# Routing scores with the halves of the routing matrix side by side: 16 products of 16 columns for 24 of 8

## What was changed

The two halves of the routing matrix are kept in one tile `m2`, 8 columns of high and 8 of low. Each half of the aggregate is multiplied by all 16 columns, which gives 16 products a group where there were 24, and one product of halves (low by low) that was left out before. The two groups of 8 columns come out side by side in PSUM, and VectorE adds first one, then the other to `s0`; the second addition waits for the first.

```diff
-            ("bcap", [P, PAIRS], F32), ("summing", [128, NE], F32), ("m2_hi", [128, KH, NE], F32R),
-            ("m2_lo", [128, KH, NE], F32R), ("from_idx", [P, NG, J], I32), ("tok_id", [P, NG, J], I32),
+            ("bcap", [P, PAIRS], F32), ("summing", [128, NE], F32), ("m2", [128, KH, 2 * NE], F32R),
+            ("from_idx", [P, NG, J], I32), ("tok_id", [P, NG, J], I32),
...
-                dve.tensor_copy(m2_hi[:, :, :], product).then_inc(m2_split, 1)
+                dve.tensor_copy(m2[:, :, 0:NE], product).then_inc(m2_split, 1)
                 dve.wait_ge(m2_split, 1)
-                dve.tensor_tensor(m2_lo[:, :, :], product, m2_hi[:, :, :].bitcast(F32), ALU.subtract
+                dve.tensor_tensor(m2[:, :, NE:2 * NE], product, m2[:, :, 0:NE].bitcast(F32), ALU.subtract
                                   ).then_inc(m2_split, 1)
...
             def sum_score(g):
                 dve.wait_ge(c_scm, g + 1)
-                dve.tensor_tensor(score[:, :, :], s0[:, g, :, :], SC[0:P, 0:J * NE].rearrange("p (j e) -> p j e", j=J),
-                                  ALU.add).then_inc(c_score, 1)
+                both = SC[0:P, 0:J * 2 * NE].rearrange("p (j v e) -> p j v e", j=J, v=2)
+                dve.tensor_tensor(score[:, :, :], s0[:, g, :, :], both[:, :, 0, :], ALU.add).then_inc(c_half, 1)
+                dve.wait_ge(c_half, g + 1)
+                dve.tensor_tensor(score[:, :, :], score[:, :, :], both[:, :, 1, :], ALU.add).then_inc(c_score, 1)
...
                 for j in range(J):
                     rows = slice(P * j, P * (j + 1))
                     for m in range(KH):
-                        last = product(SC[0:P, NE * j:NE * (j + 1)],
-                                       (aggt_hi[:, g % 2, m, rows], aggt_lo[:, g % 2, m, rows]),
-                                       (m2_hi[:, m, :], m2_lo[:, m, :]), m == 0, m == KH - 1)
+                        for n, left in enumerate((aggt_hi, aggt_lo)):
+                            last = pe.matmul(SC[0:P, 2 * NE * j:2 * NE * (j + 1)], left[:, g % 2, m, rows], m2[:, m, :],
+                                             start=m == 0 and n == 0, stop=m == KH - 1 and n == 1,
+                                             skip_group_check=True)
                 last.then_inc(c_scm, 1)
```

More of the change, by code:

```diff
@@ L105, in build @@
         (att_bc, stat, mv, var, rstd, nbias, tok_st, tok_c, s0, sig, neg_half, pos_half, rmsw, tie, pair_mask,
-         tri, not_before, ones, base, bcap, summing, m2_hi, m2_lo, from_idx, tok_id, score, rank, sel, slot,
+         tri, not_before, ones, base, bcap, summing, m2, from_idx, tok_id, score, rank, sel, slot,
          t_col, dup_mask, dup_rest, scat_idx, row_of_edge, idx_now, row_now, atb) = run_of(
@@ L266, in build @@
         c_bn, c_aggr, c_var, c_rstd, c_nb = sem("c_bn"), sem("c_aggr"), sem("c_var"), sem("c_rstd"), sem("c_nb")
+        c_half = sem("c_half")
         c_score, c_route, c_oh = sem("c_score"), sem("c_route"), sem("c_oh")
```

## The program it belongs to

```python
# x: (10000, 1024); 5000 edges; HID = 256; 8 experts, top 2
edge_index = jnp.stack([src, dst])
x = x + gnn(_layernorm(x), edge_index, rms_w, W_down, Wl, Wr, att, W_up)   # ends in: out @ W_up
xn = _layernorm(x)
scores = jnp.einsum('bnd,ed->bne', xn, expert_tokens)     # routing scores, 8 a token
_, topk_idx = jax.lax.top_k(scores, 2)
for i in range(8):
    w = jnp.mean(topk_idx == i)                           # per token
    outputs = outputs + expert_mlp(xn, i) * w             # W1, W2, W3 with gelu
return x + outputs
```

## Baseline

| what | figure |
|---|---|
| time, median of 3 runs | 1845.0 us |
| span of the profiled execution | 1843.7 us |
| pass over groups, about | 784 to 1167 us of the span |
| TensorE products / weight loads busy, whole span | 89% / 69% |
| VectorE busy, whole span | 66% |
| chain that ended last: PE / DMA, whole span | 66% / 18% |
| of it: stores `rows_x<-cx` | 14% |
| GB/s in the slices 783.6 to 829.7, 829.7 to 875.8, 875.8 to 921.9 us | 175, 231, 254 |

### Its profile

One profiled execution on the slowest core, in us unless ns is written; L12 is line 12 of the kernel. 1 busy time (PEld: TensorE's weight loads), 2 busy tenths in 40 slices (PEclk: granted clock), 3 DMA queues, 4 the chain that ended last, 5 costly groups with the idle time before them and its releaser, 6 DMA issues.

```text
span 1843.7 us, 27480 instructions
## 1 busy us (share of the span) xinstructions
PE 1641.3 (89%) x8361; PEld 1266.5 (69%) x8361; DVE 1209.4 (66%) x2315; ACT 729.4 (40%) x1263; POOL 715.3 (39%) x741
## 2 busy tenths in 40 slices
PE   4899999999958667299999999399999999999997
PEld 3788888888844224188887777277777777777775
DVE  4655555555515566568787777567777777777775
ACT  3344445544413228000000000066666666566663
POOL 2211122222228850146555554534444444444432
PEclk9899999999979888788888888699999999999999
DMA  9344444444154442279989889576767667676420
GB/s 236 88 134 134 133 124 119 117 115 125 46 161 121 110 136 65 104 175 231 254 236 248 250 226 247 169 222 207 223 210 219 213 203 211 214 214 191 129 63 14
DMA packets 136558, 305.93 MB, mean 166 GB/s; under 512 B 78543, under 2 KB 80845, under 8 KB 129067
## 3 DMA queue, kind: packets, MB, share of 16 engines
q1 hardware_dynamic: 67001, 175.73, 36.1%
q0 software_dynamic: 66208, 108.34, 19.2%
q10 hardware_dynamic: 3234, 20.48, 3.6%
HBM read 219.78 MB, written 138.85 MB: 195 GB/s over the span
## 4 chain that ended last, share of the span: by engine, by line
PE 66%; DMA 18%; POOL 5%; DVE 4%; issue 3%; SPq 3%; ACT 1%; DVEq 0%; POOLq 0%; ACTq 0%
DMA rows_x<-cx 14%; PE psum L1845 12%; PE psum L1532 12%; PE psum L1534 11%; PE psum L1533 11%; PE psum L1813 6%; PE psum L1557 4%; PE psum L1550 3%; PE psum L1843 3%; POOL xls L620 2%; POOL td L624 2%; PE psum L1699 1%; SPq L424 1%; DMA node_table<-xld 1%; PE psum L1568 1%
## 5 line engine op out<-in xcount | busy, mean ns | idle before, releaser
L1845 PE MATMUL psum<-w_raw,gl 128*128 128x512 f32 x528 | 269.4, 592 | 0.0
L869 ACT ACTIVATE xt_hi<-psum 128x512 fp32r<-128x512 f32 x264 | 150.8, 597 | 239.8 <-PE psum L1813 239.8
L1459 DVE TENSOR_TENSOR xt_lo<-psum,xt_hi 128x512 fp32r<-128x512 f32 x264 | 176.3, 688 | 79.7 <-ACT xt_hi L869 79.6
L1472 DVE SCALAR_TENSOR_TENSOR xb<-psum,xb 128x512 f32<-128x512 f32 x264 | 176.1, 687 | 28.5 <-PE psum L1845 28.4
L1813 PEld LDWEIGHTS psum<-ident,xn 128*128 128x128 f32 x1056 | 126.5, 142 | 94.0 <-issue 68.5
L971 DVE TENSOR_TENSOR axt_lo<-psum,axt_hi 128x500 fp32r<-128x500 f32 x160 | 108.5, 678 | 108.3 <-ACT axt_hi L748 108.3
L863 ACT ACTIVATE xn<-xb 128x1024 f32<-128x1024 f32 x132 | 156.1, 1232 | 55.7 <-DMA xb<-rows_x,idx_in 55.7
L712 POOL DMA_INDIRECT out<-xb,idx_in x132 | 134.4, 1018 | 106.5 <-issue 60.0
L847 ACT ACTIVATE aggt_hi<-psum 128x500 fp32r<-128x500 f32 x40 | 21.6, 586 | 381.7 <-PE psum L1729 381.7
L1813 PE MATMUL psum<-ident,xn 128*128 128x128 f32 x1056 | 150.1, 275 | 25.1 <-ACT xn L863 24.5
L700 POOL DMA_INDIRECT xb<-rows_x,idx_in x132 | 146.1, 1107 | 57.6 <-issue 52.9
(11 more groups left out here) (274 smaller groups left out, 3958.5 us busy)
## 6 DMA issues: line engine op xcount, KB each, us to landing
rows_x<-cx SPq DMA_DIRECT2D x20, 1806.0 KB
w_raw<-in_L_ffn_W SPq DMA_DIRECT2D x140, 256.0 KB, 6.4
cx<-in_x SPq DMA_DIRECT2D x20, 1792.0 KB
ax<-in_x SPq DMA_DIRECT2D x19, 1792.0 KB
node_table<-trow ACTq DMA_DIRECT2D x19, 896.0 KB
node_table<-xld SPq DMA_DIRECT2D x10, 500.0 KB
rows_x<-cx SPq DMA_DIRECT2D x20, 209.6 KB
cx<-in_x SPq DMA_DIRECT2D x20, 208.0 KB
```

What stands on the lines that cost most here:

```text
L869: act.activation(xt_hi[:, 2 * q:2 * q + 2, :].rearrange("p k n -> p (k n)"), T_R[q % 2], ACT.Copy).then_inc(r_hi, 1)
L1459: dve.tensor_tensor(xt_lo[:, 2 * q:2 * q + 2, :].rearrange("p k n -> p (k n)"), T_R[q % 2], xt_hi[:, 2 * q:2 * q + 2, :].rearrange("p k n ...
L1472: dve.scalar_tensor_tensor(piece, Y[u], 0.5, piece, ALU.mult, ALU.add).then_inc(r_res, 1)
L1845: pe.matmul(Y[u], gl2[:, t % 2, rows], w3_raw[:, t % N3, HALF * n:HALF * (n + 1)], start=False, stop=True, skip_group_check=True).then_inc ...
```

## Timing with the edit

The edit hardly moved the run time (-0.25%).

| | before | after |
|---|---|---|
| time, median of 20 runs each | 1844.5 us | 1839.73 us |
| ratio after to before, 95% interval | | 0.9975 (0.9965 to 0.9986) |
| span of the profiled execution | 1843.7 us | 1840.1 us |
| first store to second store, first groups | 17.06 us | 15.28 us |

The change is faster by 0.25%, some 4.6 us. The profiled execution after took 1841.84 us by the clock of the runs. Single runs of either kernel spread over 10 us (1834.79 to 1846.2 us after), so one pair of profiles can't carry the total. These two differ by 3.6 us, and 2.15 us of that stand before the pass over groups has begun (its first gather starts at 775.61 us before, at 773.46 us after), in stages that the change leaves alone.

What follows compares the result with a forecast made beforehand. Transfers were taken to bound the pass from the fourth group on, TensorE the first groups and the last: 3.5 us plus 1.1 us, less some 0.5 us, about 4 us; with 1 us for the clock, 5 us, giving 1840 us (1835 to 1845.5).

Steps and rivals of the forecast that it cites:

- A product of 16 columns keeps the pace of its weight load: TensorE's scores: 16 columns take 0.11 us like 8, so a group falls from 2.6 to 1.8 us, saving 0.9 us.
- The first groups run through TensorE: While the first buffers fill, the chain runs through TensorE; four groups' scores save 4.4 us, of which 3.5 us count.
- In the later groups the transfers set the pace: From the fourth group on, stores and the loads waiting on them set the pace, 20.77 us a store; TensorE's saving buys nothing.
- The last group's scores save 1.1 us: Last group, input already there: the chain runs through TensorE, scores took 3.3 us, and a third, 1.1 us, is saved.
- VectorE's second addition costs 0.18 us: VectorE's added step costs 0.18 us a group, on the path only in the first groups and the last, some 0.5 us.
- The clock may add 1 to 3 us: TensorE's clock staying up past the shorter scores may add 1 to 3 us of gain; 1 us counted.
- The strongest way to slower: TensorE idles longer before scores, its clock falls oftener, large products take 0.63 us: about 1850 us; chance of slower 0.08.

## Afterwards

### Why the time came out as forecast, and which steps did not

The kernel takes 0.9975 of the time of before (0.9965 to 0.9986), 4.6 us less, and 0.9976 when timed again. The cause is TensorE's shorter scores, in two places, and neither brought the gain alone: in the first four groups, which they bring forward by some 3 us, and in the later groups, where by the timed runs fewer products take less time. How the later groups gain isn't shown. With the change in the first four groups alone the ratio was 1.0004 (0.9987 to 1.0021), in the later groups alone 0.9997 (0.998 to 1.0014). What shows the first part: with 8 products a group in the later groups, the old form for the new one in the first four took the ratio from 0.9957 (0.994 to 0.9975) to 0.9992 (0.9979 to 1.0005). What shows the second: with the first groups new, doubling the later groups' products from 16 to 32 took it to 1.0011 (0.9993 to 1.0028), and 24 of the old form there to 1.0004.

Point by point, as the prediction put it:

- **A product of 16 columns keeps the pace of its weight load, 0.11 us: held.** Two took 0.22 us at the higher clock, and 0.21 us each at the lower. The Trainium skill, "TensorE: Matmul & The Clock Gate", section "LDWEIGHTS (loading the stationary operand)", has the time of a weight load from the number of its columns, P / 1.2 ns, whatever the rows: for 125 columns an estimate of 104 ns. The pace in this trace, 0.11 us, is near it at the higher clock; at the lower one it is twice that.
- **The first groups run through TensorE, and four sets of scores there save 4.4 us, of which 3.5 us count: the place was right and the size near, the way there was not.** Measured from the first gather, the second store went out after 55.2, 56.9 and 56.5 us in the three traces with the old form in the first groups and after 52.5 to 54.3 us (mean 53.0) in the six with 16 products: 3.2 us sooner, with one of the four sets still to come. The third store, behind all four, went out 2.9 us sooner (73.7 and 70.7 us in the mean). From the first store to the second a group saved 1.8 us (17.06 to 15.28 us between stores, the same within 0.02 us in all nine traces), twice the 0.9 us that the count of products gives. The other half goes with the clock. In the 5 us behind the 24 products of the second, third and fourth groups the granted clock was 0.50 to 0.72 in eight cases of nine (three traces), behind 16 products 1.00 in all 18 (six traces). By an estimate, 5 us at 0.66 cost 1.7 us against the full clock, so TensorE alone would have saved more than 1.8 us a group. What is left is VectorE's pace, 15.28 us: its waits for TensorE fell from 6.4 to 0.7 us between 798 and 850 us. That fewer products still would gain nothing there is argued, as no run tried it. The third store of the kernel after went out behind the landing of the second, which ended the growth of the lead.
- **In the later groups the transfers set the pace and TensorE's saving buys nothing: wrong.** This is the step that failed. The stores follow the transfers there in the chain of waits, but the time still moved with TensorE's work: with the first groups new, 32, 16 and 8 products gave 1.0011, 0.9976 and 0.9957, and 24, tried in two ways, 1.0004 and 0.9983. The prediction argued from the time of one store (20.77 us) and the GB/s that TensorE has slack; it was busy for 246 of 258 us there before, and stores went out 17 to 22 us apart, so single groups may well have had none. VectorE's waits for TensorE don't show the way, though: they were 20.8 us with 32 products and none with 16, but 0.2 us with 24 products of 16 columns, and 6.3 us with 8 when the first four groups had the old form. Taking all ratios as a sum of two parts, least squares, weighted by the intervals, gives an estimate of 2.3 us for the first four groups and 1.8 us for eight products in the rest, 4.1 us of the 4.6, each of the two uncertain by about its own size.
- **The last group's scores save 1.1 us, its input being there already: wrong in the reason, not settled in the size.** Its input was not there. The load was issued 12 to 13 us ahead of the first residual, in both kernels, and the residual started on its landing (1.77 us of waiting before, 3.18 us after). Behind it TensorE did hold the second residual before, for 1.23 us, and from the first residual to the end of the statistics it was 15.0 us before and 13.7 us after. But with the old form left in the last group it was 13.7 us too, and 14.1 and 14.6 us in two traces with the new form. From the last load's issue to the end of the span it took 706.0 us before and 704.4 and 705.9 us in two traces after, inside the spread of the other traces (702.9 to 707.2 us), so a saving of 1.1 us can't be told.
- **VectorE's second addition costs 0.18 us where it is on the path: held** by its size, 0.19 us. What it costs in the sum was not taken apart.
- **The clock may add 1 to 3 us, 1 us counted: too little in the first groups,** where about half of the 1.8 us from the first store to the second goes with it.
- **The strongest way to slower, a clock that falls oftener: did not come.** In the later groups (872 to 1130 us) the granted clock was 0.87 before and 0.92 after. The price it named, 0.63 us for a large product at the lower clock, is that of the first one alone; those behind it came every 0.43 us, against 0.23 us at the higher clock.

So it is in part luck that the forecast of 1840 us met 1839.73 us: nothing was counted for the later groups, where the estimate from the runs is 1.8 us, and in its place stood 1.1 us for the last group, which the runs can't tell from none, and 1 us for the clock, which stood on no row.

Two things stay open. How a gain is made in the later groups and carried to the end is not shown by any trace. In the profiled pair the waits for the loads grew by what the waits for TensorE lost (52.1 and 52.2 us in total), the stores stand right behind the loads in nearly every group, and from the first gather to the last load it took 362.1 us before, 362.3 us after and 355.0 us in a second trace of the same kernel; the gain shows in the medians of many runs alone. Even from 16 to 8 products, where no wait for TensorE was left to take away, the time fell again (0.9976 to 0.9957, intervals that overlap). And the two parts seem to help each other: with the old form in the first groups, 8 products for 16 in the later ones gave 0.9992 for 0.9997, with the new form 0.9957 for 0.9976. The runs are too spread to size that.

### What to carry to other kernels

Small products that each load new weights can cost the same whatever their few columns, here 0.11 us with 8 and with 16: put what they multiply side by side and load less often. A stage in which transfers set the pace on average need not be deaf to a compute engine that is busy for 95% of it: try a dose in either direction, with enough runs, before writing the saving off, and don't take waits that vanish from one trace for time won, as others can grow by as much. And count a lead of the first groups only as far as the next bound lets it, here VectorE's 15.28 us.

### What the runs showed of the hardware that was not expected

In the second, third and fourth groups the granted clock of the next 5 us was 0.50 to 0.72 behind 24 products of 8 columns in eight cases of nine, and 1.00 behind 16 products of 16 columns in all 18; the saving there was 1.8 us a group where the count of products gives 0.9 us; in the later groups it rose from 0.87 to 0.92. Lateness of the first groups, 16.6 us at the third store with 48 products for 24, came out at the end as 16.5 us (12 to 24), while a lead of some 3 us did not when the later groups kept the old form (1.0004).
